# Loads of the later groups begun by ScalarE's queue in place of SP's

**Profiler page.** One profiled execution on the slowest core, in us unless ns is written; L12 is line 12 of the kernel. 1 busy time (PEld: TensorE's weight loads), 2 busy tenths in 40 slices (PEclk: granted clock), 3 DMA queues, 4 the chain that ended last, 5 costly groups with the idle time before them and its releaser, 6 DMA issues.

```text
span 2337.4 us, 33497 instructions
## 1 busy us (share of the span) xinstructions
PE 2160.2 (92%) x11786; PEld 826.8 (35%) x11786; DVE 1740.9 (74%) x3304; ACT 1214.6 (52%) x1357; POOL 297.2 (13%) x468
## 2 busy tenths in 40 slices
PE   4859999999989999999999889589999999999898
PEld 2532333333333333333333244323333333332465
DVE  6459888887677989898887557578888888883321
ACT  2323566655544666666664533116666666667111
POOL 2431114212231000000000003200000000000000
PEclk8977999999999999999999899869999999999899
DMA  7875041503014105023001304233005031000100
GB/s 210 193 260 74 2 58 18 71 5 46 22 33 81 22 2 74 1 27 48 2 34 41 64 19 129 81 68 53 2 1 74 2 57 19 1 2 1 41 18 18
DMA packets 96973, 115.34 MB, mean 49 GB/s; under 512 B 11872, under 2 KB 80371, under 8 KB 96435
## 3 DMA queue, kind: packets, MB, share of 16 engines
q1 hardware_dynamic: 95730, 110.37, 23.0%
q0 software_dynamic: 1088, 2.89, 0.5%
HBM read 70.43 MB, written 43.06 MB: 49 GB/s over the span
## 4 chain that ended last, share of the span: by engine, by line
PE 79%; DVE 12%; issue 3%; DMA 2%; ACT 2%; SPq 1%; POOL 1%; POOLq 0%; DVEq 0%; ACTq 0%
PE ps L1378 22%; PE ps L1356 20%; PE ps L1410 18%; DVE mxb L1806 7%; PE ps L1532 4%; PE ps L1289 3%; PE ps L1541 2%; PE ps L1296 1%; PE ps L1238 1%; PE ps L1388 1%; PE ps L1475 1%; PE ps L1246 1%; PE ps L1279 1%; DMA scr_v<-arena 1%; PE ps L1290 1%
## 5 line engine op out<-in xcount | busy, mean ns | idle before, releaser
L1806 DVE TENSOR_REDUCE mxb<-ps 128x1 f32<-128x512 f32 (+4 forms) x2304 | 1355.2, 646 | 141.2 <-PE ps L1356 117.5
L1072 ACT ACTIVATE arena<-ps 128x1024 f32<-128x1024 f32 (+4 forms) x1152 | 1076.7, 985 | 681.5 <-PE ps L1410 679.9
L1356 PE MATMUL ps<-arena 96*128 96x512 bf16 (+2 forms) x2688 | 778.2, 347 | 40.3 <-DVE mxb L1806 26.4
L1410 PE MATMUL ps<-arena 99*128 99x512 bf16 (+3 forms) x2304 | 647.5, 374 | 7.7 <-DMA arena<-scr_m 7.0
L1378 PE MATMUL ps<-arena 128*32 128x512 f32 (+4 forms) x4608 | 598.5, 592 | 3.0 <-POOL arena L919 1.7
L1356 PEld LDWEIGHTS ps<-arena 96*128 96x128 bf16 x2688 | 216.7, 98 | 641.7 <-issue 513.7
L1410 PEld LDWEIGHTS ps<-arena 99*128 99x128 bf16 (+1 forms) x2304 | 213.1, 99 | 246.5 <-ACT arena L1072 36.2
L857 POOL CAST mparts<-mneg 16x128 bf16<-16x128 f32 x48 | 13.5, 281 | 1195.0 <-DVE mneg L1820 1185.0
L1378 PEld LDWEIGHTS ps<-arena 128*32 128x32 f32 (+1 forms) x4608 | 91.1, 108 | 200.4 <-issue 171.6
L1532 PE MATMUL ps<-xT,arena 128*128 128x512 f32 x192 | 85.8, 608 | 1.2 <-ACT xT L1006 1.2
L819 POOL TENSOR_TENSOR rs<-ve,mhalf 128x4 f32<-128x4 f32 (+1 forms) x34 | 35.2, 1035 | 384.7 <-DVE ve L1715 235.4
(11 more groups left out here) (230 smaller groups left out, 1332.3 us busy)
## 6 DMA issues: line engine op xcount, KB each, us to landing
arena<-scr_k SPq DMA_DIRECT2D x72, 256.0 KB, 8.7
arena<-scr_q SPq DMA_DIRECT2D x60, 256.0 KB, 13.1
scr_v<-arena SPq DMA_DIRECT2D x12, 1024.0 KB, 5.7
arena<-scr_v SPq DMA_DIRECT2D x12, 1024.0 KB, 18.2
scr_k<-arena SPq DMA_DIRECT2D x36, 256.0 KB, 3.3
scr_q<-arena SPq DMA_DIRECT2D x36, 256.0 KB, 2.3
arena<-scr_q SPq DMA_DIRECT2D x48, 64.0 KB, 2.4
scr_m<-mparts SPq DMA_DIRECT2D x144, 4.0 KB, 1.4
```

What stands on the lines that cost most here:

```text
L1072: act.activation(probs[2 * (s % 2) + pair][0:kn, :, c0:CH], ps[0:kn, 2 * pair:2 * pair + 2, c0:CH], ACT.Exp, scale=scales[plan.units[u][0] ...
L1356: mm = pe.matmul(ps[:, b, at:at + n], sq[0:QROWS, j, q0:q0 + P], sk[0:QROWS, j, kb * CH:kb * CH + n], start=True, stop=not masked)
L1410: mm = pe.matmul(ps[0:kn, j, c0:CH], sk[0:QROWS + 3, j, kt * P:kt * P + kn], sq[0:QROWS + 3, j, qc * CH + c0:qc * CH + CH], start=True, st ...
L1806: dve.tensor_reduce(dst, ps[:, b, 0:nj * n].rearrange("p (j n) -> p j n", j=nj), AX.X, ALU.max).then_inc(ring_free, 1)
```

**Old kernel.**

| what | value |
| --- | --- |
| time, median of 3 runs | 2334.13 us (2333.03 to 2338.89) |
| profiled execution: time, span | 2339.38 us, 2337.4 us |
| TensorE (PE) busy | 2160.2 us, 92% |
| VectorE (DVE) busy | 1740.9 us, 74% |
| ScalarE (ACT) busy | 1214.6 us, 52% |
| GpSimd (POOL) busy | 297.2 us, 13% |
| chain that ended last | PE 79%, DVE 12%, issue 3%, DMA 2%, ACT 2% |
| loads of stacked keys | 72 issues of 256 KB, median 8.7 us from issue to landing |
| loads of stacked queries | 60 of 256 KB, 13.1 us; 48 of 64 KB, 2.4 us |
| loads of values | 12 of 1024 KB, 18.2 us |
| granted TensorE clock, mean | 0.958 |

**Computes.**

```python
scores = jnp.einsum('bhqd,bhkd->bhqk', Q, K)            # attention 1: 2048 x 2048, causal
att = jax.nn.softmax(scores / jnp.sqrt(sk), axis=-1)    # attentions 2, 3: 2048 x 1601
out = jnp.einsum('bhqk,bhkd->bhqd', att, V)
```

**Change tried.**

`load_kv` and `load_q` move out of SP's block and take the engine as an argument. SP keeps the loads that its list has before the first step (those of group 1 of attentions 1 and 3), and the first group's. The other entries of the list, nine of keys and values and seven of queries, are issued by ScalarE's queue, at the end of the step that they are listed for. For the queries of group 1 of attention 2, ScalarE waits until all chunks of attention 2's queries have been stored.

```diff
--- before.py
+++ after.py
@@ -567,6 +567,28 @@
 
             return ps[:, 4 + 2 * u:6 + 2 * u, :].rearrange("p b (r e) -> p (b r) e", e=E)
 
+        def load_kv(eng, a, g):
+            gi = (a - 1) * NG + g
+            half = g % 2
+            if gi >= 2 * NG + 2:
+                eng.wait_ge(sem("acc_out_2"), START + NC * (gi - 2 * NG - 1))
+            elif gi >= 2:
+                eng.wait_ge(sem("acc_out_1"), START + NC * (gi - 1))
+            for blk in range(6):
+                eng.dma_start(stackK[half][D * blk:D * blk + D, :, :],
+                             scr_qk[f"k{a}"][K_PARTS[blk], g * 64:g * 64 + 64, :]
+                             .rearrange("(h d) q -> d h q", d=D)).then_inc(sem(f"kv_in_{half}"), 16)
+            eng.dma_start(vg[half].rearrange("p k h d -> p k (h d)"),
+                         scr_v[f"v{a}"][:, g * 128:g * 128 + 128].rearrange("(k p) n -> p k n", p=P))\
+              .then_inc(sem(f"kv_in_{half}"), 16)
+
+        def load_q(eng, a, g, chunk=None):
+            at, n, done = (0, S, sem(f"q_in_{g % 2}")) if chunk is None else (chunk * CH, CH, sem(f"q{a}_in_{chunk}"))
+            for blk in range(6):
+                eng.dma_start(stackQ[g % 2][D * blk:D * blk + D, :, at:at + n],
+                             scr_qk[f"q{a}"][Q_PARTS[blk], g * 64:g * 64 + 64, at:at + n]
+                             .rearrange("(h d) q -> d h q", d=D)).then_inc(done, 16)
+
         block = ctx.enter_context(nc.Block())
 
 
@@ -629,28 +651,6 @@
                              vst[w].rearrange("p r h d -> p r (h d)")).then_inc(v_out[w], 16)
 
 
...
             def move_maxima(run, u):
 
                 a, g, qc = PLANS[run].units[u]
@@ -675,7 +675,7 @@
                 sp.wait_ge(sem(f"q{a}_out"), START + 48 * (c + 1))
                 if a == 2 and c == 0:
                     sp.wait_ge(sem("acc_out_1"), START + NC * (NG - 1))
-                load_q(a, 0, c)
+                load_q(sp, a, 0, c)
 
             def rows_of(scr, c):
                 return scr[c * CH:(c + 1) * CH, :].rearrange("(r p) e -> p r e", p=P)
@@ -708,13 +708,12 @@
                 sp.dma_start(ew3, A["ew3"]).then_inc(ew_in, 16)
 
             def attend(run):
-                for _, kind, what in PLANS[run].sp:
+                for at, kind, what in PLANS[run].sp:
                     if kind == "max":
                         move_maxima(run, what)
-                    elif kind == "kv":
-                        load_kv(*what)
-                    elif kind == "q":
-                        load_q(*what)
+                    elif kind in ("kv", "q"):
+                        if at < 0:
+                            (load_kv if kind == "kv" else load_q)(sp, *what)
                     elif kind == "q2":
                         move_q(2, what, q2_parts)
                     elif kind == "h2":
@@ -740,8 +739,8 @@
             for w in range(2):
                 sp.wait_ge(parts_out[w], START + 48 * NC)
             sp.wait_ge(v_out[0], START + 16 * NC)
-            load_kv(1, 0)
-            load_q(1, 0)
+            load_kv(sp, 1, 0)
+            load_q(sp, 1, 0)
             pass_c()
             for w in range(2):
                 sp.wait_ge(parts_out[w], START + 48 * 2 * NC)
@@ -1074,6 +1073,11 @@
                                        scale=scales[plan.units[u][0]]).then_inc(sem(f"exp_{run}"), 1)
                     if kt == 0 and u > 0:
                         take_acc(u - 1)
+                    for at, kind, what in plan.sp:
+                        if kind in ("kv", "q") and s <= at < s + 1:
+                            if kind == "q" and what == (2, 1):
+                                act.wait_ge(sem("q2_out"), START + 48 * NC)
+                            (load_kv if kind == "kv" else load_q)(act, *what)
                 take_acc(len(plan.units) - 1)
 
             attend(1)
```

More of the change, by code:

```diff
@@ L629, in store_v @@
                              vst[w].rearrange("p r h d -> p r (h d)")).then_inc(v_out[w], 16)
[L632 to L652, removed]
             def move_maxima(run, u):
```

**Outcome.** Change in run time: +5.2%.

The kernel takes 2459.45 us (median of four runs, 2453.02 to 2465.70), against 2334.40 us before (median of four runs too): 1.0521 times as long, 95% interval 1.0498 to 1.0544, or 125 us more. The profiled execution took 2455.16 us with a span of 2453.4 us, 116.0 us more than the span before.

What follows compares the result with a forecast made beforehand. The prediction took TensorE, busy 92% of the span, to set the pace in the attention loops. Its terms, 84 + 3 + 5 - 3 + 5 = 94 us more, gave 2428 us likeliest, range 2392 to 2460.

Steps and rivals of the forecast that it cites:

- Its mechanism: Attention loops: ScalarE's queue fills behind the value load's many small pieces, as SP's did, and no exponential starts meanwhile.
- 84 + 5: Six groups loading keys, values and queries: 84 us from held issues, plus 5 us for slower clock after each pause.
- the hold of ScalarE: Six groups loading keys, values and queries back to back: 16.75 less about 3 us of slack, say 14 each: 84 us.
- The clock: After each pause of TensorE the clock would be slower; 5 us added.
- The maxima: Row maxima on SP would no longer queue behind loads, so TensorE waits less; a credit of 3 us.
- The side terms: Three loads of keys and values alone, 3 us; queries of group 1 of attention 2 waiting for stores, 5 us.
- The way to the other side: ScalarE's queue takes thirteen loads unheld, 5.8 us a group mostly hidden, maxima sooner: 2330 us; chance of over 0.3% faster 0.03.

**Why the prediction was right, and where its sum was short.**

The measured outcome is 125 us more, 2459.45 against 2334.40 us. The main cause is that the first query issue behind each 1 MB value load was held in ScalarE's queue, and ScalarE with it: in six groups TensorE idled 12.7 to 13.8 us for the exponentials, 79.8 us in all, and ran on at a lower clock. The forecast was 2428 us, 94 us more, with a range up to 2460. Its mechanism held; smaller terms did not, and that the time still lies in the range is in part luck: it is 0.55 us inside its upper end, and two of the four runs lie above it. The profiled executions lie 116.0 us apart, 22 us over the forecast's sum: 9 of them fell to the six groups (98.0 against 84 + 5), 1 to the queries that wait for their stores, and some 12 to the end of attention 2 and the mixture stage, where the forecast had about 1.

**The main cause, right: the hold of ScalarE.** The forecast said that the first query issue behind the value load would hold ScalarE's queue as it had held SP's, so that no exponential starts and TensorE waits 14 us in each of six groups, 84 us. The trace after shows ScalarE's issues taking 13.0 to 14.1 us for the six queries and TensorE idle 12.7 to 13.8 us, 79.8 us in all. With the value load put last in ScalarE's queue the six query issues took 2.84 us instead of 13.41, and the wait for the exponentials fell from 86.0 to 21.1 us. With the queries on SP and the values on ScalarE, six query issues 2.5 us behind the value load took 2.66 us, in the one group where they went out so soon behind it. In the changed kernel SP, too, issued three stores in 1.23 us while ScalarE was held. So the hold belongs to the queue that carries the value load. It is not special to query loads: in the kernel before, a store that came next behind a value load on SP was held 10.51 us (SP's timeline at the first group of attention 3).

```profile
1319.28 0.43 SPq L643 DMA_DIRECT2D arena<-scr_v  x1
1319.82 10.51 SPq L689 DMA_DIRECT2D scr_h<-o_sb  x1
```

That the small pieces of the value load (2048 rows of 512 bytes, by the code) fill the queue is the likely reason; size and number of pieces were not varied.

The Trainium skill's Perfetto Trace Analysis, "DMA Instruction — HWDGE (DVE, Sync)", says that the profiled time of such an instruction covers generating its descriptors but not the movement of the data. The trace agrees: on SP before, the value load's issue shows 0.43 us and its landing took 18.2 us in the median; on ScalarE after, 0.45 and 16.6 us. The hold is on the row of the next issue, up to 11.67 us in the changed kernel.

**The clock, mis-sized: 5 us forecast, about 18 in the holds.** The six groups lost 98.0 us, 18.2 us more than TensorE's idle time in the holds; 16.7 us of it is the same matmuls being busy longer than before. The granted clock fell to half (1.2 of 2.4 GHz) during each hold and was still there when TensorE resumed (0.55 on average over 6.7 us at one of them). With filler matmuls in the holds the clock stayed at 1.00 in all six, the six groups lost 89.2 us, and the kernel took 2449.35 us, 10 us less than the change. So about 9 us of the 18 in the holds' traces is shown to be the clock; whether the rest is too is not settled, as with filler the clock still fell for a short time behind the hold in four of the six groups.

**The maxima, wrong in sign: a credit of 3 us forecast, 4.4 us lost.** The step that failed is "the maxima no longer queue behind loads". They had not queued behind them in the later groups: at group 2 of attention 3 SP's list sent them first and began the loads when they were back, 3.9 us later. On two queues nothing keeps that order. In the change the maxima's store and load took 11.27 and 12.12 us beside the loads there, and it hardly showed (11.4 us of waiting against 7.0) because TensorE was then held anyway. With the hold removed alone, that waiting rose to 48.4 us and the kernel still took 2439.35 us. Beginning the loads of five groups three steps later, behind the maxima, as well brought 2387.28 us, while doing so with the hold in place left 2454.80. So either cost hides behind the other, and the hold is the one that sets the time of the change.

The Trainium skill's DMA: Bandwidth & Descriptors, "Issuing engines are not separate DMA queues", states that DMAs from different engines run on the same 16 DMA engines and interleave, so that another issuer saves only issue time. The trace agrees: 4 KB stores on SP's queue, 1.4 us from issue to landing in the median before, took 11.27 us beside a group's loads on ScalarE's.

**The side terms.** The queries of group 1 of attention 2, which wait on ScalarE for the last stored chunk, cost 6.4 us, with 5 forecast. The loads of keys and values without queries were forecast at about 1 us each: at the first the matmuls fell back 1.0 us, at the second 0.0, at the third (first group of attention 3) 6.1 us, of which 2.7 are the longer wait for the maxima there (9.7 against 7.0 us). The end of attention 2 and the mixture stage lost 13.5 us with this third load, and the forecast had nothing for the remaining 7.4. There TensorE's busy time grew by 9.4 us at a lower clock, as these stretches show, the first of before, the second of the same work after (columns as above: clock 0.95 and 0.90).

```profile
1262.00:1480.00 218.00, 194.45 (x888) 95.62 (x889) 139.31 (x386) 82.66 (x112) 33.09 (x35) 0.95 0.25 63
```

```profile
1331.00:1563.00 232.00, 203.83 (x885) 100.06 (x884) 138.85 (x385) 82.99 (x112) 33.06 (x35) 0.90 0.24 59
```

With the queries kept on SP the same stage lost only 4.3 us; why the clock came out lower in the changed kernel was not tried and stays open.

**The way to the other side, wrong in its end.** It was said that without the long hold the kernel would end at 2330 us, with the thirteen issues of a group hidden in ScalarE's slack. Thirteen unheld issues still stop ScalarE about 6 us, more than its slack of about 3 us, and cost 4.2 to 6.2 us a group in the kernel without hold and with the loads behind the maxima, which took 2387.28 us. The best of the kernels with loads on ScalarE, which besides kept the queries on SP, took 2351.29 us, 0.6% over before.

**What to carry to other kernels.**

The cost of moving a DMA issue to a computing engine was here the time that the queue held that engine, which the issue rows of the engine that did it before had shown (16.75 us a group), less the engine's slack at that step (about 3 us) and not its idle share of the span (48%). An ordered list on one queue also keeps transfers apart in time: before it is split over two queues, look for a small transfer on the critical path that the list had let go first. And when a long wait is removed, expect a shorter one that ran inside it to show.

**What the runs showed of the hardware.**

An issue of 0.45 us became one of 10.6 to 11.7 us in the changed kernel, and up to 12.86 us in the kernel with later loads, when it stood next behind a 1 MB load of 512-byte rows in the same queue; the load's own issue took 0.45 us. With the load in the other queue six such issues took 2.66 us, in one group. Between two profiled executions the hold of the same code was not the same: the six query issues at group 3 of attention 1 took 13.64 us in the change and 15.24 us in the kernel with later loads, where nothing was edited for that group. The granted clock fell to half in each of the six holds of about 13 us, and stayed at 1.00 in them while 56 matmuls filled them.
